# One transfer and one first product per graph in layer 1, reordered pieces, and the last two blocks summed on TensorE

**Profiler page.** One profiled execution on the slowest core, in us unless ns is written; L12 is line 12 of the kernel. 1 busy time (PEld: TensorE's weight loads), 2 busy tenths in 40 slices (PEclk: granted clock), 3 DMA queues, 4 the chain that ended last, 5 costly groups with the idle time before them and its releaser, 6 DMA issues.

```text
span 98.2 us, 1537 instructions; the slowest of 8 cores (96.2 to 98.2 us)
## 1 busy us (share of the span) xinstructions
PE 82.3 (84%) x514; PEld 72.3 (74%) x514; DVE 63.2 (64%) x198; ACT 48.3 (49%) x112; POOL 50.6 (52%) x93
## 2 busy tenths in 40 slices
PE   3993696699889996979999999999999999998000
PEld 3992585569458874838999978899999999997000
DVE  0530399736923789945088939839739798838890
ACT  1301244474579965689964267894547002224200
POOL 6509235989898998995506928855000202000250
PEclk9999999999999999999999999999999999999855
DMA  2779899992000000000000000000000001010003
GB/s 56 192 186 271 163 163 339 348 398 113 0 3 0 7 0 0 0 0 7 0 0 0 0 0 0 0 7 0 0 0 0 0 7 53 0 57 0 0 0 107
DMA packets 3180, 6.08 MB, mean 62 GB/s; under 512 B 482, under 2 KB 1762, under 8 KB 3044
## 3 DMA queue, kind: packets, MB, share of 16 engines
q1 hardware_dynamic: 2880, 5.90, 20.5%
q10 hardware_dynamic: 292, 0.09, 0.6%
HBM read 5.46 MB, written 0.52 MB: 61 GB/s over the span
## 4 chain that ended last, share of the span: by engine, by line
PE 45%; POOL 23%; DVE 13%; DMA 7%; ACT 3%; issue 3%; SPq 1%; POOLq 1%; DVEq 0%
PE bank L1224 14%; PE bank L1267 10%; DMA adjt<-in_adj_t 7%; POOL rstd L374 6%; POOL w_lo L360 5%; PE bank L1053 5%; POOL w_raw L393 2%; POOL adj_diag L331 2%; PE bank L1039 2%; DVE bn L739 2%; PE bank L1172 2%; PE bank L1200 2%; PE bank L1154 2%; POOL var_eps L368 2%; DVE room L767 2%
## 5 line engine op out<-in xcount | busy, mean ns | idle before, releaser
L385 POOL TENSOR_TENSOR rstd<-var_eps,minus_half 128x2 f32<-128x2 f32 (+1 forms) x5 | 3.4, 689 | 23.8 <-DVE var_eps L929 23.7
L1224 PE MATMUL bank<-conv_h,w_hi 128*128 128x256 f32 x52 | 15.2, 292 | 0.0
L1224 PE MATMUL bank<-conv_h,w_lo 128*128 128x256 f32 x52 | 14.7, 283 | 0.0
L1224 PE MATMUL bank<-conv_l,w_hi 128*128 128x256 f32 x52 | 14.7, 283 | 0.0
L360 POOL TENSOR_TENSOR w_lo<-w_raw,w_hi 128x384 fp32r<-128x384 f32 (+1 forms) x13 | 13.0, 1017 | 2.1 <-ACT w_hi L598 2.1
L1224 PEld LDWEIGHTS bank<-conv_h,w_hi 128*128 128x128 f32 x52 | 9.9, 190 | 0.0
L1224 PEld LDWEIGHTS bank<-conv_h,w_lo 128*128 128x128 f32 x52 | 9.8, 189 | 0.0
L1224 PEld LDWEIGHTS bank<-conv_l,w_hi 128*128 128x128 f32 x52 | 9.8, 189 | 0.0
L374 POOL TENSOR_TENSOR rstd<-var_eps,minus_half 128x2 f32<-128x2 f32 x12 | 9.0, 752 | 0.5
L401 POOL TENSOR_TENSOR room<-room 96x512 f32<-96x512 f32 x4 | 5.2, 1292 | 7.6 <-ACT room L550 7.6
L1039 PE MATMUL bank<-bias_parts,part_rows 128*128 128x512 f32 (+1 forms) x18 | 6.6, 405 | 0.0
(11 more groups left out here) (148 smaller groups left out, 238.4 us busy)
## 6 DMA issues: line engine op xcount, KB each, us to landing
w_raw<-in_w_split SPq DMA_DIRECT2D x1, 1280.0 KB, 14.0
adjt<-in_adj_t SPq DMA_DIRECT2D x4, 256.0 KB, 7.1
adj<-in_adj SPq DMA_DIRECT2D x2, 512.0 KB, 12.4
w_raw<-in_w_split SPq DMA_DIRECT2D x1, 576.0 KB, 12.9
x_in<-in_x SPq DMA_DIRECT2D x4, 128.0 KB, 5.9
mask<-in_mask SPq DMA_DIRECT2D x2, 256.0 KB, 12.4
out_x<-room SPq DMA_DIRECT2D x3, 128.0 KB, 1.7
w_all<-in_w_full SPq DMA_DIRECT2D x1, 320.0 KB, 7.5
```

Source lines behind the costliest of these rows:

```text
L1224: op = pe.matmul(out.rearrange("p (g n) -> p g n", g=2), block_of(wp, w), part[which][:, :, k:k + half], start=(at == 0 and n == 0), stop= ...
```

**Old kernel.**

| what | before |
|---|---|
| time, median of 3 runs | 100.47 us (100.44 to 100.72) |
| the profiled execution's own time, and its span | 100.03 us, 98.2 us |
| cores' spans in it | 96.2 to 98.2 us |
| PE, DVE, ACT, POOL busy | 82.3, 63.2, 48.3, 50.6 us |
| PE busy in 38 to 53 us, 53 to 58 us | 14.00 of 15, 4.89 of 5 |
| PE idle for `adjt` of graph 1 of pair a, up to 9.29 us | 1.5 us |
| POOL busy in 38 to 53 us | 9.41 of 15 |
| PE busy in 87 to 98.2 us | 3.54 of 11.2, clock 0.74 |

**Task.**

```python
x = _layernorm(x + prelu(adj @ (x @ W) + bias))                       # layer 0
x = _layernorm(x + relu(((1 + eps) * x + adj @ x) @ W1 + b1) @ W2 + b2)   # layer 1, hidden 256
# layer 2: attention, scores multiplied by adj, masked, softmax
x = _layernorm(x + softmax(where(mask, (x @ W @ x.T) * adj, -1e30)) @ x)
# layer 3: a convolution of 17 taps over the nodes, a message sum, and a gated unit
x_conv = relu(bn2(conv17(relu(bn1(conv1(x))))) + x)
s = x @ w_se.T + b_se                                                 # 3 dimensions
x_nmp = (exp(-dist(s, s)) * adj) @ relu(x @ w_msg.T + b_msg)
gi, gh = concat([x_conv, x_nmp]) @ w_ih.T + b_ih, x @ w_hh.T + b_hh   # gates r, z, n
r, z = sigmoid(gi_r + gh_r), sigmoid(gi_z + gh_z)
n = tanh(gi_n + r * gh_n)
x = _layernorm(x + (1 - z) * n + z * x)
```

**Change tried.**

- Inputs: the rows and the transposed adjacency of one graph come in one transfer (4 in place of 8); the vector columns and layer 0's weight come in one transfer on the same queue behind the first graph, in place of two on ScalarE's queue.
- Layer 0's and layer 1's pieces are cut per graph; layer 1's first product is 2 x 256 columns per graph, not 512 columns of both graphs per half of the hidden layer, and so are the ReLUs behind it.
- Exponentials, features, differences, sums of messages, gate and convolution pieces are cut finer; the order of every engine's list is new. The differences have their room in `adj`, not in `x_in`.
- Last two blocks of pair b: GpSimd forms t * x3; TensorE sums 3I x3 + I (t x3) - I ((t - 1) n) in PSUM, and statistics and scaling read PSUM. Two diagonal matrices are made for it on GpSimd.

```diff
-            load_x(a, 0)
-            load_adjt(a, 0)
-            load_x(a, 1)
-            load_adjt(a, 1)
-            load_x(b, 0)
-            load_adjt(b, 0)
-            load_x(b, 1)
-            load_adjt(b, 1)
-            load_w_full(1, 1, FULL_BLOCKS)
+            load_x_adjt(a, 0)
+            load_first()
+            load_x_adjt(a, 1)
+            load_x_adjt(b, 0)
+            load_x_adjt(b, 1)
+            load_w_full()
...
+            def sum_parameters():
+
+                pool.wait_ge(sem("ident"), 1)
+                pool.tensor_scalar(three_diag[:, :], ident[:, :], 3.0, None, ALU.mult)
+                pool.tensor_scalar(minus_diag[:, :], ident[:, :], -1.0, None, ALU.mult).then_inc(sem("sum_diags"), 1)
+
+            def old_product(p, lo, hi):
+
+                pool.wait_ge(sem("gates"), step(p, lo, hi))
+                pool.tensor_tensor(p.x_share[:, lo:hi, :], p.gates[:, lo:hi, P:2 * P], p.x3[:, lo:hi, :], ALU.mult)\
+                    .then_inc(sem("old_product"), 1)
...
             constants()
+            ones(a)
             bias_rows()
-            ones(a)
             layer_parameters()
-            add_self(a)
+            ones(b)
+            add_self(a, 0)
             rsqrt(0, a, 0)
+            zero_edges(a)
+            add_self(a, 1)
             rsqrt(0, a, 1)
+            add_self(b, 0)
             rsqrt(0, b, 0)
-            add_self(b)
+            zero_edges(b)
             rsqrt(0, b, 1)
+            add_self(b, 1)
+            rsqrt(1, a, 0)
             sum_taps(0, 4)
             sum_taps(4, 8)
-            rsqrt(1, a, 0)
             rsqrt(1, a, 1)
+            sum_parameters()
             low_weights(0)
-            low_weights(1)
-            conv_parameters()
-            low_weights(2)
-            low_weights(3)
-            ones(b)
-            low_weights(4)
             rsqrt(1, b, 0)
             rsqrt(1, b, 1)
+            low_weights(1)
+            low_weights(2)
+            conv_parameters()
+            low_weights(3)
+            low_weights(4)
             low_weights(5)
...
-            def layer1_hidden(p):
-                pe.wait_ge(sem("u1"), 2 * p.n)
-                if p.k == 0:
-                    pe.wait_ge(sem("w_full_in1"), 16)
+            def layer1_hidden(p, g):
+
+                pe.wait_ge(sem("u1"), 2 * p.k + g + 1)
+                if p.k == 0 and g == 0:
+                    pe.wait_ge(sem("w_full_in"), 16)
                 for j in range(2):
-                    pe.matmul(p.bank[:, 3 - 3 * j, :], w_at("w1", j), p.u1, start=True, stop=True).then_inc(sem("h1_ps"), 1)
...
+                    op = pe.matmul(p.bank[:, 3 - 3 * g, j * nodes:(j + 1) * nodes], w_at("w1", j), p.u1[:, graph(g)],
+                                   start=True, stop=True, skip_group_check=True)
+                op.then_inc(sem("h1_ps"), 1)
...
+            def sum_shares(p, lo, hi):
+
+                pe.wait_ge(sem("sum_diags"), 1)
+                pe.wait_ge(sem("new_pre"), 2)
+                for k in range(lo, hi):
+                    pe.matmul(sum_of(p, k), three_diag[:, :], p.x3[:, k, :], start=True, stop=False)
+                pe.wait_ge(sem("old_product"), summed(p, lo, hi))
+                for k in range(lo, hi):
+                    pe.matmul(sum_of(p, k), ident[:, :], p.x_share[:, k, :], start=False, stop=False)
+                pe.wait_ge(sem("new_share"), step(p, lo, hi))
+                for k in range(lo, hi):
+                    op = pe.matmul(sum_of(p, k), minus_diag[:, :], p.y3[:, k, :], start=False, stop=True)
+                op.then_inc(sem("y3_sum"), 1)
+
             warm_up()
-            layer0_bias(a)
-            layer0_nodes(a)
+            layer0_nodes(a, 0)
+            layer0_bias(a, 0)
+            layer0_bias(b, 1)
+            layer0_bias(b, 0)
+            layer0_bias(a, 1)
             layer0_channels(a, 0)
+            layer0_nodes(a, 1)
             layer0_channels(a, 1)
-            layer0_bias(b)
-            layer0_nodes(b)
+            layer0_nodes(b, 0)
+            layer0_nodes(b, 1)
             layer0_channels(b, 0)
             layer1_nodes(a, 0)
             layer0_channels(b, 1)
+            layer1_hidden(a, 0)
+            layer1_bias(a, 0)
+            layer1_out(a, 0)
             layer1_nodes(a, 1)
-            layer1_hidden(a)
-            layer1_bias(a)
-            layer1_out(a)
             layer1_nodes(b, 0)
+            layer1_hidden(a, 1)
             layer1_nodes(b, 1)
...
-            gate_state(b, 1)
-            gate_state(b, 0)
-            gate_messages(b, 1)
-            gate_messages(b, 0)
             gate_conv(b, 0)
             gate_conv(b, 1)
-            gate_state(b, 3)
-            gate_messages(b, 3)
             gate_state(b, 2)
             gate_messages(b, 2)
             gate_conv(b, 2)
+            gate_state(b, 3)
+            gate_messages(b, 3)
             gate_conv(b, 3)
+            sum_shares(b, 2, 3)
+            sum_shares(b, 3, 4)
```

More of the change, by code:

```diff
@@ L107, in graph_tiles @@
             return slice(tiles * g, tiles * (g + 1))
-        vec = sb("vec", [P, len(VEC)])
+        first = sb("first", [P, len(VEC) + P])
+        vec, w0 = first[:, 0:len(VEC)], first[:, len(VEC):len(VEC) + P]
         w_all = sb("w_all", [P, FULL_BLOCKS * P])
@@ L179, in __init__ @@
                 self.hc = own("hc", [P, 2, half + pad, 2])
-                x_flat = self.x_in[:, :, :].rearrange("p k c -> p (k c)")
-                self.diffs = [x_flat[:, 0:2 * (half + pad)].rearrange("p (g n) -> p g n", g=2),
-                              own("diff1", [P, 2, half + pad])]
+                spare = self.adj[:, :, :].rearrange("p k n -> p (k n)")
+                self.diffs = [spare[:, n * 2 * (half + pad):(n + 1) * 2 * (half + pad)].rearrange("p (g n) -> p g n", g=2)
+                              for n in range(2)]
                 self.conv_h = [own(f"conv_h{n}", [P, 2, half + pad], F32R) for n in range(3)]
@@ L235, in _, with load_x_adjt, load_first @@
         def _(sp):
[L236 to L242, removed]
+            def load_x_adjt(p, g):
+                sp.dma_start(p.x_adjt[:, g, :], x_adj_t_d[p.k][:, g, :]).then_inc(sem(f"x_adjt_in{g}_{p.k}"), 16)
+            def load_first():
+                sp.dma_start(first[:, :], vec_w0).then_inc(sem("first_in"), 16)
             def load_adj(p):
@@ L397, in multiply_factors @@
             def multiply_factors(p, side):
-                pool.wait_ge(sem("factors"), 2 * p.k + ("right", "left").index(side) + 1)
+                pool.wait_ge(sem("factors"), 4 * p.k + 2 * ("right", "left").index(side) + 2)
                 first, second = p.factors[side + "0"], p.factors[side + "1"]
@@ L477, in copy_u1, with hidden @@
                 act.activation(p.u1[:, graph(g)], p.bank[:, 2 * g, 0:nodes], ACT.Copy).then_inc(sem("u1"), 1)
[L479 to L482, removed]
+            def hidden(p, g):
+                act.wait_ge(sem("h1_ps"), 2 * p.k + g + 1)
+                for j in range(2):
+                    op = act.activation(p.h1[:, j, graph(g)], p.bank[:, 3 - 3 * g, j * nodes:(j + 1) * nodes], ACT.Relu,
+                                        bias=vcol("b1_lo" if j == 0 else "b1_hi"))
+                op.then_inc(sem("h1"), 1)
             def copy_x2t(p, g):
@@ L496, in exponentials @@
                 act.activation(p.minus_max[:, at], p.row_max[:, at], ACT.Copy, scale=-1.0).then_inc(sem("minus_max"), 1)
[L497 to L500, removed]
+            def exponentials(p, k):
+                act.wait_ge(sem("minus_max"), 2 * p.k + k // tiles + 1)
+                act.activation(p.expo[:, k, :], p.expo[:, k, :], ACT.Exp, bias=p.minus_max[:, k:k + 1],
+                               accum_out=p.row_sum[:, k:k + 1]).then_inc(sem("expo"), 1)
             def copy_expo_t(p, g):
@@ L540, in hidden_conv, with features, high_features @@
                                ACT.Relu, bias=bn_shift[:, 0:1], scale=bn_scale[:, 0:1]).then_inc(sem("hc"), 1)
-            def features(p, side):
-                if side == "right":
-                    act.wait_ge(sem("s_ps"), p.n)
-                    if p.k == 0:
[L547 to L558, removed]
+            def features(p, name):
+                act.wait_ge(sem("s_ps"), p.n)
+                if p.k == 0:
+                    act.wait_ge(sem("vectors"), 1)
+                n = list(FACTORS).index(name)
+                act.activation(p.factors[name], p.bank[0:FEATS, 3, :], ACT.Identity, bias=factor_bias[0:FEATS, n:n + 1],
+                               scale=vec[0:FEATS, V[f"{name}_a"]:V[f"{name}_a"] + 1]).then_inc(sem("factors"), 1)
+            def high_features(p, side):
+                act.wait_ge(sem("features"), 2 * p.k + ("right", "left").index(side) + 1)
+                part = p.feat_r if side == "right" else p.feat_l
+                act.activation(part[:, :], p.factors[side + "0"], ACT.Copy).then_inc(sem("feat_high"), 1)
             def relu_msg(p):
@@ L641, in _ @@
             copy_x2t(b, 1)
```

(292 more changed lines are left out.)

301 lines of the change are left out of this document (124 added, 177 removed).

**Effect.** Slower: a run takes 1.4% more time than it did.

| | before | changed |
|---|---|---|
| time, median (lowest to highest) | 100.45 us (100.27 to 100.72, 4 runs) | 102.15 us (101.35 to 102.95, 4 runs) |
| ratio | | 1.0137 [1.0082, 1.0192] |
| median of the 8 cores' spans, profiled execution | 97.4 us | 99.2 us |

The change makes the kernel 1.4% slower: the interval of the ratio lies wholly above 1.

The account below looks back on a forecast made before the run. The prediction took TensorE to bound the kernel from about 38 us to the last gate product. It summed 100.5 - 2.8 (early idle time) - 0.6 (tail) = 97.1 us, with 8 chances in 10 between 94.9 and 99.3 us.

Parts of the forecast that it names:

- The step that failed: TensorE from about 38 us to the last gate product: bound there, so time comes only from idle spots before 58 us and the tail.
- The first term of the sum: Ahead of 58 us: of 7.0 us idle, 2.8 us were expected to go, an estimate, after GpSimd's added cost.
- The second pair's roots of layer 1: On GpSimd: these stood behind about 8 us of work, now one chunk and two diagonals, so pair b's attention starts earlier.
- The second term: Tail behind the last product: VectorE loses 1.0 us of work, TensorE's handover and product return about half; net 0.6 us.
- the earlier end of the third block's gates: In the tail: block 2's gates also end earlier; no separate size given, within the net 0.6 us.
- The way to the other side that I named: Low weights later on GpSimd: pair a's convolution waits some 4 us at its first even tap, ending at about 101 us.

**Why the prediction was wrong.**

I foretold 97.1 us, 3.3% faster; the kernel became 1.4% slower, 102.15 against 100.45 us. The main cause of that outcome is one that the forecast did not hold: the new order of GpSimd's and VectorE's lists puts VectorE's copies on top of GpSimd's products. GpSimd then holds VectorE, two copies of 0.30 us last 2.2 us each, a convolution operand of the second pair of graphs comes some 3 us late, and TensorE stands still for 3.2 us. With two waits added on GpSimd that keep its products behind those copies, and nothing else changed, the kernel took 98.06 us, ratio 0.9746 to the kernel before against the change's 1.0137: 3.9% of the time hung on it.

Point by point:

- The step that failed: the kernel is bound by TensorE from 38 us on and the change takes almost no work from it, so time can only be won, in the idle spots ahead of 58 us and in the tail. The first half held where TensorE had its operands: it was busy 17.00 of 17 us between 70 and 87 us before and after. But the sum had no term for what the new lists could do to a full stage, as though it stayed full, and none for VectorE and GpSimd holding each other up. Between 53 and 58 us TensorE's busy time fell from 4.86 to 3.21 us on core 1, in a wait of 3.2 us for VectorE.
- The first term of the sum: 2.8 us of the idle time ahead of 58 us go. The right sign, mis-sized. With GpSimd's waits added, the last gate's tanh ends at 88.99 us (median of the eight cores, one execution each), before at 90.14 us: 1.15 us, and not 2.8. The second pair's roots of layer 1 did come earlier by 5.9 us (31.2 against 37.1 us), and still little was gained. In part the finer pieces seem to cost work: with GpSimd's waits added, the odd taps of pair a moved ahead on TensorE and the last two blocks' sum put back on VectorE, TensorE's busy time on core 1 was 82.60 us, before 81.56 us, about 1 us more (some matmul records can be missing, so this is rough). What took the rest is not shown; no run has the early part of the change alone.
- The second term: the tail gives 0.6 us net. Held. From the last gate's tanh to the end of the span the median of the cores is 7.25 us before and 6.52 us with GpSimd's waits added, 0.73 us less. From the kernel with GpSimd's waits and the odd taps of pair a moved ahead, putting the last two blocks' sum back on VectorE cost 0.56 us (98.41 against 97.85 us); the little that remains fits the earlier end of the third block's gates, which no run took alone.
- The way to the other side that I named: low weights late on GpSimd, some 4 us of waiting at the first even tap of pair a, 101 us. The size was near (102.15 us, a wait of 3.2 us at the first even tap of pair b), but by luck, as the mechanism was another. The low weights were in time: the chunk that those taps need was done at 50.4 us, and they began at 52.7 us without a wait. GpSimd harmed not by being late but by being busy, and the victim was VectorE's copy for pair b.

The loss on one core adds up so. On core 1 the last gate's tanh ends at 92.89 us after and 89.94 us before, 3.0 us later. The wait takes 3.2 us; the half clock behind it, from about 60.6 us (0.80 on average in the window from 60 to 61 us) to 64 us, takes about half of 3.4 us, 1.7 us (an estimate from the windows). That is 4.9 us; the 1.9 us between it and 3.0 us are what the rest of the change gave back, taken as the remainder and not measured. The span grew by 2.0 us, as the tail was 0.95 us shorter. On cores 0 and 2 the same 3.2 us of waiting left the clock at 1.00 behind it, and core 0's tanh ended only 1.5 us later, which leaves a remainder of about the same size, 1.7 us.

The order on TensorE was the second condition: the loss needed both. With only the first pair's odd taps moved ahead of the second pair's even taps the kernel took 99.1 us (ratio 0.9846 to the kernel before), although the copies were as slow as ever, because other work filled the wait; with GpSimd's waits and this order together it took 97.85 us, no better than with GpSimd's waits alone. So the order decides whether the delay reaches TensorE in one piece, and the collisions are what makes the delay. That the collisions are the cause, and not the new place of the differences, is shown: the same copy between the same tiles took 0.30 us when GpSimd stood still.

The Trainium skill, "SBUF — State Buffer", section "Who interferes with whom", says that GpSimd's only pair of SBUF ports is VectorE's second pair, that an instruction holds it to its end while the other side fully blocks, that copies and casts in a two-port mode take it, and that a VectorE instruction with two SBUF inputs contends with a GpSimd instruction that reads SBUF. For GpSimd's products and weight splits the trace agrees: copies end about 0.16 us after such an instruction does, and subtractions of two SBUF operands grow from 0.43 to 1.12 us. Beside GpSimd's instructions on 128 x 2 elements it shows no hold: a copy inside a root took 0.30 us, and the subtraction behind it 0.44 us.

**What to carry to other kernels.**

When a change reorders lists, check which VectorE copies and two-operand instructions will run beside GpSimd's large ones; six instructions of VectorE lost 6 us here, and with two semaphore waits on GpSimd, the engine with slack, pair b's operand came 3 us earlier, which was enough. A stage that is 100% busy says nothing about how early its operands are: look at how much lead each has before calling it safe, and put independent work, not the pair that lags, at the head of an in-order list. A wait of 3.2 us on TensorE cost an estimated 4.9 us on core 1, as the clock fell behind it.

**What the runs showed of the hardware that was not expected.**

- A waiting copy need not get its turn where GpSimd goes from one instruction straight to the next: those that started at 50.77 and 55.95 us waited through two GpSimd instructions each, a product and a low-weight split right behind it (to 52.84 and 58.00 us), and ended about 0.16 us after the second. Behind the first split GpSimd paused; behind the other it did not, its next instruction is recorded from 57.96 us on, and yet the copy came through. What decides at which boundary a copy gets in stays open. With a gap made behind the product the copy ended 0.17 us after the product (50.54 + 1.28 = 51.82 against 50.16 + 1.49 = 51.65 us).
- It also hits instructions on few partitions: a subtraction of 32 x 512 elements took 1.96 us beside GpSimd's low weights in the kernel with the added waits, and 0.68 us in the changed kernel, where GpSimd was idle then. GpSimd's instructions on 128 x 2 elements held nothing up: a copy took 0.30 us wholly inside a root of 0.71 us.
- The same wait of 3.1 to 3.2 us, in one execution, left the clock at 1.00 between 58 and 70 us on cores 0 and 2, at 0.86 on average on cores 1, 3, 5, 6 and 7, and at 0.72 on core 4, whose span is 1.7 us above the next. The split between cores is not of this execution alone: in another of the changed kernel (101.94 us) cores 1 and 5 have a mean clock of 0.988 and spans of 98.5 and 98.7 us, the other six 0.971 to 0.979 and 99.2 to 100.1 us.
